# A decoder block on one core: the DRAM store of the key scores is trimmed to the distances in use, into a ring of four zeroed slots

**Trace summary.** How to read it: one execution, slowest core, us unless ns; L and a number is a source line. 1 busy time by engine, 2 the same in 40 slices (tenths; PEclk the granted TensorE clock), 3 DMA queues, 4 the chain that set the end, 5 groups by cost and what they waited for, 6 DMA issues and landing times. The chain is left out here.

```text
span 822.6 us, 15385 instructions
## 1 busy us (share of the span) xinstructions
PE 735.0 (89%) x5396; PEld 613.5 (75%) x5396; DVE 556.4 (68%) x1238; ACT 449.3 (55%) x1111; POOL 266.8 (32%) x287
## 2 busy tenths in 40 slices
PE   4689999999958589999999989999999965699995
PEld 3367777777746468889888878889888854588884
DVE  3267777777855747567577566567577585699973
ACT  1234454444533355766665755765665753577764
POOL 6222223222324830222120220212120211577764
PEclk9699999999998979999999999999999986899999
DMA  5599889988983330001000020001000000000000
GB/s 162 159 282 258 231 251 263 264 241 241 249 257 96 109 71 1 2 1 59 18 1 1 9 71 0 2 1 52 25 1 1 2 1 0 1 7 21 14 21 32
DMA packets 86684, 71.45 MB, mean 87 GB/s; under 512 B 27151, under 2 KB 80715, under 8 KB 86603
## 3 DMA queue, kind: packets, MB, share of 16 engines
q1 hardware_dynamic: 69307, 59.54, 25.7%
q10 hardware_dynamic: 17296, 10.88, 4.4%
HBM read 41.43 MB, written 28.97 MB: 86 GB/s over the span
## 5 line engine op out<-in xcount | busy, mean ns | idle before, releaser
L592 POOL TENSOR_TENSOR soft<-soft,neg_top 112x448 f32<-112x448 f32 x64 | 59.7, 934 | 151.7 <-DVE neg_top L615 151.7
L1151 POOL TENSOR_TENSOR h_tail<-x_T,h_head 128x448 fp32r<-128x448 f32 x24 | 36.6, 1543 | 203.3 <-DVE x_T L1325 162.1
L508 ACT COPY prob_T<-pt_ps 112x448 f32<-112x448 f32 x64 | 34.2, 534 | 62.0 <-PE pt_ps L439 62.0
L384 PE MATMUL log_ps<-rhs,lhs 128*112 128x112 f32 x512 | 61.4, 263 | 3.0 <-DMA lhs<-p2c_scratch 3.0
L384 PEld LDWEIGHTS log_ps<-rhs,lhs 128*112 128x112 f32 x512 | 55.3, 178 | 4.7 <-DMA lhs<-p2c_scratch 3.4
L601 DVE COPY p2c_staged<-rel_ps 112x896 f32<-112x896 f32 x32 | 34.9, 1091 | 30.5 <-PE rel_ps L363 24.2
L515 ACT ACTIVATE soft<-soft 112x448 f32<-112x448 f32 x64 | 37.1, 579 | 27.4 <-issue 22.0
L522 ACT COPY c2p_staged<-rel_ps 112x896 f32<-112x896 f32 x32 | 29.0, 907 | 28.6 <-PE rel_ps L363 28.6
L1901 PE MATMUL sums_ps<-wdn_T,hq_T 128*128 128x256 f32 x168 | 41.6, 389 | 3.3 <-ACT hq_T L1685 2.0
L611 DVE TENSOR_TENSOR soft<-log_ps,c2p 112x448 f32<-112x448 f32 x64 | 39.4, 616 | 6.6 <-PE log_ps L384 6.4
L615 DVE TENSOR_REDUCE neg_top<-soft 112x4 f32<-112x448 f32 x64 | 39.7, 620 | 2.2
(11 more groups left out here) (263 smaller groups left out, 2117.6 us busy)
## 6 DMA issues: line engine op xcount, KB each, us to landing
p2c_scratch<-p2c_staged SPq DMA_DIRECT2D x32, 392.0 KB, 3.7
ctx_rows<-in_ctx_dram SPq DMA_DIRECT2D x5, 1500.0 KB
lhs<-p2c_scratch SPq DMA_DIRECT2D x32, 224.0 KB, 3.8
c2p_scratch<-c2p_staged ACTq DMA_DIRECT2D x32, 168.0 KB, 4.7
c2p<-c2p_scratch SPq DMA_DIRECT2D x32, 168.0 KB, 3.4
c2p_scratch<-c2p_staged ACTq DMA_DIRECT2D x32, 128.0 KB, 3.6
c2p<-c2p_scratch SPq DMA_DIRECT2D x32, 128.0 KB, 3.5
q_scratch<-qk_T SPq DMA_DIRECT2D x8, 448.0 KB, 4.6
```

What stands on the lines that cost most here:

```text
L384: mm = pe.matmul(log_ps[0:S, q, i * S:(i + 1) * S], lhs[:, d, 4 * q + i], rhs[:, d, 4 * q + i], start=True, stop=True)
L592: pool.tensor_tensor(t, t, neg_top[:, v % 3, quad(q)].unsqueeze(2).broadcast_to([S, 4, S]), ALU.add).then_inc(s_sub, 1)
L1151: pool.tensor_tensor(h_tail[:, k], h[:, k], h_head[:, k], ALU.subtract).then_inc(s_ht, 1)
```

**Timings so far.**

| what | value |
|---|---|
| median of 3 runs | 827.05 us (823.49 to 829.76) |
| the profiled execution: its time, its span | 824.3 us, 822.6 us |
| TensorE busy (matmul) | 735.0 us, 89% of the span |
| VectorE busy | 556.4 us, 68% |
| ScalarE busy | 449.3 us, 55% |
| GpSimd busy | 266.8 us, 32% |
| DMA moved | 71.45 MB, mean 87 GB/s |

**Computes.**

```python
relpos = jnp.clip(qi[None, :] - qi[:, None], -WIN + 1, 0) + (WIN - 1)
rk = (e @ Wrk + brk).reshape(WIN, nh, hd)
rq = (e @ Wrq + brq).reshape(WIN, nh, hd)
c2c = jnp.einsum('bqhd,bkhd->bhqk', q, k)
qps = jnp.einsum('bnhd,whd->bhnw', q, rk)
c2p = qps[:, :, qi[:, None], relpos]
kps = jnp.einsum('bnhd,whd->bhwn', k, rq)
p2c = kps[:, :, relpos, qi[None, :]]
logits = (c2c + c2p + p2c) / math.sqrt(hd * 3.0)
causal = qi[None, :] <= qi[:, None]
attn = jax.nn.softmax(jnp.where(causal, logits, finfo.min), axis=-1)
```

**Patch.** The p2c scratch becomes a ring of four slots, and the store of a unit becomes two DMAs: keys 0 to 63 with all 112 distances, and keys 64 to 111 with distances 0 to 47 of each head. The store waits until the load that read the slot four units earlier is done. The entries that are never written are set to zero once, before the units begin, from the zeroed corner of `lhs`. The counts of the semaphore that tells a unit's stores go from 48 to 64.

```diff
-        p_scr = nc.dram_tensor("p2c_scratch", [NU, S, HH * S], F32, kind="Internal").ap()
+        p_scr = nc.dram_tensor("p2c_scratch", [RING, S, HH * S], F32, kind="Internal").ap()
...
+        s_zero = sem("p2c_scratch_zeros_written")
...
             def store(v):
                 if not unit(v):
                     return
-                i = v % STAGES
+                i, d = v % STAGES, v % RING
                 sp.wait_ge(s_pe, v + 1)
-                sp.dma_start(p_scr[v], st_p[:, i].rearrange("s h n -> s (h n)")).then_inc(s_st[i], 16)
+                after(sp, s_in[d], 96 * (v // RING))
+                rows = st_p[:, i].rearrange("s h n -> s (h n)")
+                sp.dma_start(p_scr[d, 0:CUT], rows[0:CUT]).then_inc(s_st[i], 16)
+                sp.dma_start(p_scr[d, CUT:S].rearrange("s (h n) -> s h n", h=HH)[:, :, 0:S - CUT],
+                             rows[CUT:S].rearrange("s (h n) -> s h n", h=HH)[:, :, 0:S - CUT]).then_inc(s_st[i], 16)
...
-                c, p = c_scr[d], p_scr[v]
-                sp.wait_ge(s_st[i], 48 * (v // STAGES + 1))
+                c, p = c_scr[d], p_scr[d]
+                sp.wait_ge(s_st[i], 64 * (v // STAGES + 1))
...
             sp.wait_ge(s_made, MADE + 3 * RING)
+            for i in range(RING):
+                sp.dma_start(p_scr[i, CUT:S].rearrange("s (h n) -> s h n", h=HH)[:, :, S - CUT:],
+                             lhs[CUT:S, i, :, S - CUT:]).then_inc(s_zero, 16)
+            sp.wait_ge(s_zero, 16 * RING)
...
-                after(act, s_st[v % STAGES], 48 * (v // STAGES))
+                after(act, s_st[v % STAGES], 64 * (v // STAGES))
...
-                after(dve, s_st[v % STAGES], 48 * (v // STAGES))
+                after(dve, s_st[v % STAGES], 64 * (v // STAGES))
```

**Estimate beforehand.** The prediction took TensorE to bound the attention, with DMA engines nearly as full. At best 3.0 us of waits returned, against one more 0.6 us SyncE issue per unit: 0 to +3 us, so 828 us, range 821 to 837.

**Effect.** Run time went up by 0.92%.

| | median | range | ratio to before (95% interval) |
|---|---|---|---|
| before | 825.51 us | 823.49 to 829.76 | |
| after | 832.35 us | 828.11 to 839.27 | 1.0092 (1.0066 to 1.0118) |

The change costs 0.92%, 6.8 us by the medians. The profiled execution has a span of 828.2 us, against 822.6 us before.

A forecast was written before the change was run, and what follows sets the result against it.

The forecast's parts named there:

- the bound of 1%: Whole kernel: within 1% of the time before had chance 0.76, slower by over 1% 0.18, faster by over 1% 0.06.
- TensorE sets the pace in the middle: Self-attention, about 40 to 235 us: TensorE busy 19.55 of 20 us, untouched; at best 3.0 us of waits come back.
- The DMA engines stay about as full: Attention units: engine time changes by -5 to +4 of 99 us a unit; DMA share stays between 0.85 and 0.94.
- The issue fits, since SyncE idles 2 us a unit: SyncE in attention: one more 0.6 us issue per unit fits in 53.3 us of idle; loads go out up to 0.6 us later.
- The sum of 0 to +3 us: Whole kernel: all terms together add 0 to +3 us, so 828 us.
- The small pieces as the way to the slower side: Lower-key stores: 192 B writes cost say 60 ns, DMA passes TensorE, about 840 us; slower by over 1% had 0.18.
- The zeros and the ring: Zeros add some 4 us to SyncE's start, first load perhaps 1 to 2 us later, with slack; ring wait already met.

**Why the prediction was right in its range, and what it mis-sized.**

**The outcome and its cause.** The change cost 0.92% (825.51 to 832.35 us), inside the forecast range of 821 to 837 us and under the bound of 1%, though the interval of the ratio (1.0066 to 1.0118) reaches over it, and above the point of 828 us. The cause is the second store DMA on SyncE. It made SyncE issue the loads late, and the logits matmuls waited for them: 7.4 us over the run, against 3.0 us before. Two kernels show it from both sides. With the kernel before left as it was and one 3 KB DMA per unit added on SyncE, the ratio was 1.0078 (1.0042 to 1.0114). With the change left as it is and only its second store issued by GpSimd, it was 0.9998 (0.9963 to 1.0032).

**TensorE sets the pace in the middle: right.** It was busy 19.49 and 19.55 of 20 us in two windows in the middle after the change, against 19.55 before, and from unit 8 to unit 27 the two traces kept step to 0.15 us. So nothing was gained from moving 96 KB less per unit. The change with its second store on GpSimd also moves 96 KB less, and it shows no gain either.

**The DMA engines stay about as full: right in the main.** The forecast put the change of a unit's engine time at -5 to +4 us, and the DMA share at 0.85 to 0.94. The share was 0.96 and 0.92 in two windows in the middle, against 0.90 before. By the packet records from 60 to 235 us the 384 pieces of a unit took some 6 us, within the 4 to 13 us of the forecast. But the 48 whole rows that went away gave back only some 4 us and not 9, since the rows that stayed took longer, 222 ns in the mean against 186.

**"The issue fits, since SyncE idles 2 us a unit": the step that failed.** Two things were wrong with it. First, 53.3 us of waits over 27 units is an average, and hardly any of that time lies in the last units. In the last units, without projections, TensorE needs 4.9 us for a unit; SyncE issued there without a pause already in the kernel before, 4.9 to 5.7 us a turn. The turns became 5.0 to 7.0 us, and the last five units lost 3.3 us. The first eight units lost 3.9 us, of which a start 1.5 us earlier hid a part; SyncE spent 51.0 of the 55 us from 40 to 95 us in issues, against 38.2 us before. Second, only the added issue was counted. Its price of 0.6 us was about right where SyncE issues without a pause: the turns looked at had 0.52 us for the whole store before, and 0.49 and 0.59 us for its two parts after. But the other issues were longer too: between 60 and 210 us SyncE's time in issues rose from 98.5 to 127.7 us, 29.2 us for some 24 units, or 1.2 us a unit. SyncE's waits for the evacuation fell from 53.3 to 10.4 us. The Trainium skill (DMA: Bandwidth & Descriptors, "Issuing engines are not separate DMA queues") says that issuing from several engines saves only the sequencer's time to initiate a DMA, "which is usually small relative to the DMA itself". Here the time to issue was not small in its effect: an added issue of 0.428 us that moves 3 KB cost 0.78%, and with the second store issued by GpSimd the 0.92% came back.

**The sum of 0 to +3 us: less than half of the 6.8 us measured.** It held the late loads as covered by slack. In the kernel before, the issue of a unit's last load ended 7 to 9 us ahead of its logits in the middle of the stage, but only 2.9 to 4.1 us ahead in the last five units, and that load landed 4.0 us after the start of its issue of 0.6 us. There was nothing left to take from. After the longest of these waits in the kernel after, 2.16 us, the granted clock was 0.72 over 6 us against 1.00 before, so the matmuls behind it ran slower as well.

**The small pieces as the way to the slower side: wrong.** The forecast feared 60 ns for each write of 192 B. By the packet records, packets of 192 B had a median of 15 ns, before and after, against 27 ns for 512 B and 140 ns for whole rows of 3584 B before. With the pieces issued by ScalarE, whose queue has no other packet of 192 B, the writes alone had 15 ns too. With two stores of whole rows, so no such piece in them, the kernel was slower still (1.0141, 1.008 to 1.0203). With the pieces issued by ScalarE the logits waited 1.6 us for the loads, less than before the change, and the last five units took 22.42 us, against 23.59. (GpSimd does not separate this, for its queue moved the 384 pieces of a store as 16 packets of 4224 B, 16 of 384 B and 16 of 4 B.) The Trainium skill (DMA: Bandwidth & Descriptors, "Specifications") asks for at least 512 B for full rate. The trace agrees in kind, 12.8 GB/s (192 B in 15 ns) against 19 GB/s (512 B in 27 ns), but this was not what cost time.

**The zeros and the ring: no cost, as forecast.** The ring alone, with whole rows in it, gave 1.0018 (0.998 to 1.0055). The zeros stayed where the change puts them in the kernel with the second store on GpSimd, and that lost nothing. The first load of the scores was issued 2.9 us later (38.9 us against 36.0), more than the 1 to 2 us forecast, and the first logits still came 1.5 us sooner.

**What stays open.** In the single traces unit 0 starts between 41.3 and 45.5 us, without a relation to the number of issues, and no run shows what sets it. Why other issues are longer where there are eight of them on SyncE is not shown. And with the second store issued by ScalarE the loads were on time (1.6 us of waits), yet the kernel took 1.011 (1.0059 to 1.0161), most of it behind the attention, with more time at the clock's lower level (87 us of the trace, against 68 us before); no run settled why.

**What to carry to other kernels.**

Count the issues on each engine's DMA queue for one turn of the work, with their measured durations, and hold the sum against the shortest turn, not against the average idle time: a queue that rests 2 us per turn on average may have no rest at the end. Cutting a store into two pieces to save bytes can cost more on the issuing engine than it saves on the DMA engines; where the cut is worth having, give the second DMA to an engine that is idle, and look whether its own work is late by it.

**What the runs showed of the hardware that was not expected.**

- An issue's time did not follow bytes or pieces. On SyncE 64 whole rows took 0.49 us, 48 whole rows 0.584 us, 48 rows in 384 pieces 0.597 us, and 48 rows of 64 B 0.428 us. One store of 112 whole rows took 0.315 us where SyncE had waited just ahead of it, and 0.47 us in the median where it came straight behind another issue.
- With one issue more per unit the other issues were longer too. With the 3 KB store added (0.428 us), SyncE's time in issues between 60 and 210 us rose by 25.6 us (98.5 to 124.1), about 1.1 us a unit, and the part in issues above 0.8 us went from 12.4 to 37.8 us. Over all kernels that part was 12.4 to 21.3 us with seven issues a unit and 22.4 to 52.6 us with eight.
- GpSimd issued the DMA of 384 pieces in 0.590 us, as fast as SyncE did (0.597), and its own softmax work did not delay the kernel. Its queue moved the pieces in 48 packets a store, with 3.4% of the DMA engines' time from 60 to 235 us; issued by ScalarE they stayed 384 packets of 192 B.
- A quarter of a store's bytes less did not empty the DMA engines: 392 KB became 296 KB, and their share went from 0.90 to 0.96 and 0.92.
